# Four causal attention batches and a routed expert layer on one core: a later batch's projections by halves through the value banks, and the first batch's rotation half by half

## The chip, the cores and the metric

One core of a Trainium2 chip. The metric is the device time of one execution in microseconds (us); it is given as the median of three executions, and one further execution was taken with the hardware profiler.

## What is computed

```python
def _L0_attn_ref(x, Wq, Wk, Wv, Wo):            # x: (4, 1024, 128) float32, 16 heads of 8
    q, k, v = x @ Wq, x @ Wk, x @ Wv            # split into heads
    q, k = _apply_rope(q), _apply_rope(k)       # t * cos + t_rot * sin; t_rot swaps neighbours, with a sign
    scores = jnp.einsum('bhqd,bhkd->bhqk', q, k) / dk ** 0.5
    attn = _softmax(jnp.where(causal, scores, -jnp.inf))
    return (attn @ v, heads joined) @ Wo
x = _layernorm(x + _L0_attn_ref(x, Wq, Wk, Wv, Wo))
x = _layernorm(x + _L0_ffn_ref(x, Wr, W1, W2))  # top 2 of 8 experts, hidden width 512
```

## The kernel before, in words

Attention goes by 16 **units**: four batches of 1024 tokens, each in four groups of four heads (units 0 to 3 of a batch). A unit has 20 score steps "E" (6 for the first 512 queries, `E_HALF`, then 14 for the second 512), each of which fills a two-bank PSUM slot with transposed scores (line 965), from which ScalarE makes the exponentials (line 1164) that TensorE multiplies with the values into `opsum` (line 869). A softmax needs the row maxima first, so between the E steps of a unit stand the maxima steps "M" of the unit after it: TensorE makes the scores (line 936), VectorE reduces them (line 1265), "MT" turns the maxima (line 954), and a DMA writes them as two extra rows of the queries (line 733).

All these steps share a ring of three slots, `slot[0..2]`, in strict turn: a step is filled when the step three places earlier has been read. The other two PSUM banks are `opsum[0]` and `opsum[1]`, the value banks: the value products of the first 512 queries of a unit go to the one, those of the second 512 to the other, and ScalarE copies each out (line 1169, steps "C": bank 0 at step 8 of the unit, bank 1 at step 2 of the next). So bank 0 is idle from step 8 to the unit's end, and bank 1 in the first steps of the next unit.

The order is written by hand in Python: a dictionary from the E step's number to what follows it. `projection_plan` sets the next batch's projections, all in unit 2: "P" 0 turns x (line 889; ScalarE copies it to `xT`, line 1131), P 3 and P 1 are keys and queries (line 911), and P 5 the values (line 915). Each takes a ring slot for all 1024 tokens. Keys and queries are copied by ScalarE to `rest` or `tcos` (line 1140), GpSimd multiplies by the cosines (line 1522) and VectorE by the sines (line 1246), then VectorE swaps neighbours (line 1248); steps "G" add (GpSimd, line 674), cut off the high bits (VectorE, line 676) and subtract (GpSimd, line 679). "SK" steps bring the two parts by eight DMAs each into the stacks `stk` and `stq` of a head group (lines 703, 706; `early` holds the keys of groups 0 and 1), issued by SyncE in order with all other DMAs of the kernel. "V" lays the values out (line 1505). In unit 3, GpSimd scatters the rows of an earlier batch to the experts' lists ("S", line 1557); unit 0 has the output projection and layer norm, unit 1 the routing.

The first batch is projected in `steps_before`: x turned by four tiles at a time, then keys, swapped keys (`wkr`), queries (line 1078, into the value banks), swapped queries (`wqr`), each for all 1024 tokens; then `rotate` ("RO", lines 1215 to 1230) on VectorE by halves, with the DMAs of each half behind it ("SF", lines 721, 724), and then the values. Where TensorE would stand still, `keep_going` (line 846) multiplies the identity by itself: 7 at the start, 2 before the keys, `KEPT[0]` = 18 before the first maxima, and `KEPT[1]` = 2 in each of the first twelve maxima steps.

```python
    steps = [("P", 1, 0, m) for m in (0, 3, 4)] + [("PQ", 1, 0, 0), ("P", 1, 0, 2)] + turn(0) + fetch(0) + turn(1)
    steps += [("P", 1, 0, 5)] + fetch(1) + stack(1, 1) + laid(*range(NG))
```

## Time and profile before

| what | value |
|---|---|
| median of three executions | 823.52 us (823.11 to 824.66) |
| profiled execution, its own time | 822.8 us |
| span of the profiled execution | 821.1 us |
| busy: PE, DVE, ACT, POOL | 88%, 67%, 53%, 32% |
| mean granted TensorE clock | 0.949 of full speed |

The profile's engines are PE (TensorE matmul), PEld (its weight loads, beside PE), DVE (VectorE), ACT (ScalarE), POOL (GpSimd) and SP (SyncE). Times in rows are microseconds from the span's start. A float32 matmul appears as two records, so "x4" is two matmuls. "[3.40 <-DVE negm L1265]" behind a row says that the engine had stood idle for 3.40 us before it and that a VectorE instruction of line 1265 ended the wait. A line number is that of the kernel before.

### The profile page before, as it was taken

The numbers are of one execution on the slowest core, as the hardware profiler recorded it, in microseconds if no ns is written. First come the engines' busy times: TensorE is split into PE (matmuls) and PEld (weight loads), VectorE is DVE, ScalarE is ACT, GpSimd is POOL, SyncE is SP. The second block draws the span as 40 slices with busy tenths as digits, with TensorE's granted clock in tenths as the row PEclk, the third lists the DMA queues.
The fourth block names the chain that finished last, engine by engine and source line by source line (L and its number), as shares of the span: only waits on it lengthen the run. The fifth ranks groups of instructions, "written<-read, shape, count | busy, mean of one in ns | idle before, by whom it ended". The sixth has DMA issues, their size and how long they took to land.

```text
span 821.1 us, 19299 instructions
## 1 busy us (share of the span) xinstructions
...
## 2 busy tenths in 40 slices
...
DMA packets 45450, 49.02 MB, mean 60 GB/s; under 512 B 6992, under 2 KB 35664, under 8 KB 45360
## 3 DMA queue, kind: packets, MB, share of 16 engines
...
q8 instruction: 61, 1.00, 0.5%
...
## 4 chain that ended last, share of the span: by engine, by line
PE 66%; DVE 17%; ACT 8%; issue 3%; DMA 2%; SPq 2%; ACTq 1%; POOL 0%; POOLq 0%; DVEq 0%
PE opsum L869 14%; PE slot L965 11%; DVE negm L1265 9%; PE slot L936 8%; PE slot L1043 8%; ACT probs L1164 6%; PE slot L1058 5%; PE opsum L1058 4%; PE slot L911 2%; PE slot L982 2%; DVE tsin L1246 2%; PE slot L949 2%; SPq L706 2%; PE slot L976 2%; PE slot L915 1%
## 5 line engine op out<-in xcount | busy, mean ns | idle before, releaser
L1164 ACT ACTIVATE probs<-slot 128x1024 f32<-128x1024 f32 (+1 forms) x320 | 298.6, 939 | 245.0 <-PE slot L976 145.9
L1265 DVE TENSOR_REDUCE negm<-slot 128x2 f32<-128x1024 f32 (+2 forms) x320 | 353.7, 1117 | 108.4 <-PE slot L949 87.0
L869 PE MATMUL opsum<-probs,vaug 128*32 128x256 f32 (+3 forms) x2304 | 181.7, 399 | 2.4 <-ACT probs L1164 2.2
L1574 POOL DMA_INDIRECT y_rows<-xT,xins x78 | 82.1, 1053 | 111.8 <-DVE xT L1328 99.8
L965 PE MATMUL slot<-stq,stk 64*128 64x512 f32 (+3 forms) x384 | 78.4, 435 | 18.4 <-DVE negm L1265 17.5
L1043 PE MATMUL slot<-xinT,parts 128*128 128x128 f32 x624 | 85.8, 282 | 0.4 <-issue 0.2
L965 PE MATMUL slot<-stq,early 64*128 64x512 f32 (+3 forms) x384 | 79.1, 436 | 7.8 <-DVE negm L1265 4.7
L936 PE MATMUL slot<-early,stq 62*128 62x512 f32 (+3 forms) x384 | 74.3, 414 | 8.0 <-DVE negm L1265 4.4
L869 PEld LDWEIGHTS opsum<-probs,vaug 128*32 128x32 f32 x2304 | 49.8, 109 | 54.4 <-issue 41.3
L936 PE MATMUL slot<-stk,stq 62*128 62x512 f32 (+3 forms) x384 | 73.6, 409 | 6.9 <-DVE negm L1265 4.9
L1043 PEld LDWEIGHTS slot<-xinT,parts 128*128 128x128 f32 x624 | 78.5, 197 | 1.8 <-DVE xinT L1316 1.2
L965 PEld LDWEIGHTS slot<-stq,stk 64*128 64x128 f32 x384 | 34.6, 192 | 73.1 <-issue 39.9
L1184 ACT ACTIVATE parts<-slot 128x512 f32<-128x512 f32 x78 | 46.5, 596 | 50.7 <-PE slot L1043 50.3
L965 PEld LDWEIGHTS slot<-stq,early 64*128 64x128 f32 x384 | 34.3, 189 | 69.4 <-issue 42.3
L949 PE MATMUL slot<-maskb,pickb 64*128 64x128 bf16 (+2 forms) x768 | 56.5, 226 | 0.0
L1058 PE MATMUL slot<-w2s,parts 128*128 x312 | 44.2, 287 | 10.4 <-ACT parts L1184 9.6
L1117 ACT ACTIVATE parts<-w1s 128x512 f32 x78 | 49.1, 629 | 6.1 <-issue 3.0
L976 PE MATMUL slot<-pickb,maskb 64*128 64x64 bf16 (+1 forms) x768 | 49.1, 207 | 0.0
L936 PEld LDWEIGHTS slot<-stk,stq 62*128 62x128 f32 x384 | 34.6, 188 | 23.1 <-DVE negm L1265 10.3
L1328 DVE SCALAR_TENSOR_TENSOR xT<-slot,xins 128x128 f32<-128x128 f32 x39 | 13.7, 351 | 49.2 <-PE slot L1058 49.2
L1058 PEld LDWEIGHTS slot<-w2s,parts 128*128 128x128 f32 x312 | 40.1, 201 | 11.6 <-issue 11.5
L936 PEld LDWEIGHTS slot<-early,stq 62*128 62x128 f32 x384 | 35.5, 192 | 19.7 <-DVE negm L1265 9.8
...
## 6 DMA issues: line engine op xcount, KB each, us to landing
stq<-parts SPq DMA_DIRECT2D x116, 64.0 KB
...
stk<-parts SPq DMA_DIRECT2D x64, 64.0 KB
early<-parts SPq DMA_DIRECT2D x52, 64.0 KB
yk<-y_rows SPq DMA_DIRECT2D x6, 512.0 KB, 5.2
...
```

The lines of the kernel that those rows point to most:

```text
L869: mm = nc.tensor.matmul(opsum[half][32 * h:32 * h + 32, 512 - w + first:512 - w + last], vaug[g][:, j, h, :], probs[k % RING][:, bank, col ...
L936: mm = nc.tensor.matmul(ps[:, bank, col:col + keys], stq[g][rows, j, P * i:P * i + P].bitcast(F32R), stk[g][rows, j, 512 * part:512 * part ...
L949: mm = nc.tensor.matmul(on[:, :, keys - P + after:keys], pickb[rows, k, :], maskb[rows, k, after:].unsqueeze(1).to_broadcast([TILE_ROWS, p ...
L965: mm = nc.tensor.matmul(ps[:, bank, col:col + w], stk[g][rows, h // 2, P * j:P * j + P].bitcast(F32R), stq[g][rows, h // 2, 512 * half + 5 ...
L976: mm = nc.tensor.matmul(on[:, :, queries], maskb[rows, k, :], pickb[rows, k, queries].unsqueeze(1).to_broadcast([TILE_ROWS, pairs, TILE_RO ...
L1043: mm = nc.tensor.matmul(hid_ps[k % 2][:, P * c:P * c + P], w1e[k % SB][:, P * c:P * c + P], xinT[k % SB][:, :], start=True, stop=True, ski ...
L1058: mm = nc.tensor.matmul(y_ps[k % 2], hid[k % SB][:, P * c:P * c + P], w2s[:, bass.ds(e, 1), c, :], start=(c == 0), stop=(c == FC - 1))
L1117: nc.scalar.activation(w1e[k % SB], w1s[:, bass.ds(e, 1), :].rearrange("p e f -> p (e f)"), ACT.Copy).then_inc(w1_there, 1)
L1164: nc.scalar.activation(probs[m % RING][:, :, 0:wide], slot[s][:, :, 0:wide], ACT.Exp, scale=SCALE).then_inc(left[s], 1)
L1184: nc.scalar.activation(hid[(m - 2) % SB], hid_ps[m % 2], ACT.Relu).then_inc(hid_out, 1)
L1265: nc.vector.tensor_reduce(dst, src, AX.X, ALU.max, negate=True).then_inc(left[s], 1)
L1574: nc.gpsimd.indirect_dma_start(y_rows, bass.IndirectOffsetOnAxis(ap=xin[k % XB][:, D:D + 1].bitcast(U32), axis=0), y[k % YB], None).then_i ...
```

## The change

For batches 1 to 3:

- "P" steps go; "PH" steps stand in their place. They take no ring slot. Each handles 512 tokens in one value bank: 0 and 1 turn x, 2 and 3 are keys, 6 and 7 values, all in bank 0; 4 and 5 are queries, in bank 1. x and keys are moved from unit 2 to unit 1 (`keys_plan`), queries and values stay in unit 2 (`queries_plan`).
- VectorE multiplies keys and queries by the cosines and by the sines straight from the bank, 512 wide; ScalarE's copies of them (line 1140) and GpSimd's products (line 1522) go. The swap and the three G steps stay; both sums are now in `rest`.
- The scatters begin at step 11 of unit 2, not at step 9 of unit 3; the SK steps are spread anew, the last of them to step 6 of unit 0 in place of step 11. The DMA of the later batches' x goes from unit 1 step 11 to unit 0 step 14 (first batch).
- A value product into a bank waits until the last half in that bank has been read (`proj_left`).

For the first batch, "PF" does x, keys, swapped keys, queries, swapped queries of one half of the tokens, then of the other. The cosine and sine tables are loaded by halves; the DMA of `wq` goes ahead of that of the second half of x; the first values go behind the third maxima step ("VF"), into the value banks; all `keep_going` but the first 7 go. GpSimd clears `stq[1]` and the values' tiles behind its part of the rotation, no longer at the start.

```diff
-def projection_plan():
-    p = lambda *ms: [("P", 1, 0, m) for m in ms]
-    split = lambda which, i: [("G", 1, which, i)]
-    swap = lambda which: [("TC", 1, which, 0), ("W", 1, which, 0)]
-    return {0: p(0), 1: p(3), 2: swap(1), 3: split(1, 0), 5: p(1), 6: split(1, 1) + split(1, 2),
-            7: swap(0) + split(0, 0), 8: stack(0, 1), 10: p(5), 11: split(0, 1) + split(0, 2), 12: stack(0, 0), 14: stack(1, 1)}
...
-    s = lambda t: ("S", -1, 0, t)
+def project(db, *parts):
+    return [("PH", db, 0, i) for i in parts]
+def rotation(db, which):
+    return [("W", db, which, 0)], *([("G", db, which, i)] for i in range(SPLIT_STEPS))
+def keys_plan(db):
+    swap, add, high, low = rotation(db, 1)
+    return {9: project(db, 0), 10: project(db, 1), 12: project(db, 2), 14: project(db, 3), 16: swap + add, 18: high + low}
+def queries_plan(db):
+    swap, add, high, low = rotation(db, 0)
+    return {3: project(db, 4), 4: project(db, 5), 6: swap + add, 9: high + low, 10: project(db, 6), 12: project(db, 7)}
...
+    s = lambda t: ("S", db, 0, t)
     out = {at + t: [s(2 * t), s(2 * t + 1)] for t in range(8)}
-    out[at + 8] = [("F", -1, 0, 0)]
+    out[at + 8] = [("F", db, 0, 0)]
     return out
...
-    return (frame(0, 2, maxima_of(0, 3), merge(output_steps(0, 2, False), projection_plan()))
+    fetched = {1: stack(0, 1), 5: stack(1, 1), 11: stack(0, 0), 14: stack(1, 0)}
+    return (frame(0, 2, maxima_of(0, 3), merge(output_steps(0, 2, False), queries_plan(1), fetched, scatters(-1, 11)))
             + frame(0, 3, maxima_of(1, 0), merge(output_steps(0, 3, False), {
-                2: stack(1, 0), 6: laid(0), 7: laid(1), 8: laid(2), 11: stack(2, 1), 15: stack(2, 0)}, scatters(9))))
+                2: stack(2, 1), 5: stack(2, 0), 6: laid(0), 7: laid(1), 8: laid(2)})))
...
-    own = {3: stack(3, 1), 8: laid(3), 11: stack(3, 0)}
+    own = {3: stack(3, 1), 6: stack(3, 0), 8: laid(3)}
     return (frame(1, 0, maxima_of(1, 1), merge(output_steps(1, 0, False), end0, own))
-            + frame(1, 1, maxima_of(1, 2), merge(output_steps(1, 1, False), end1)))
+            + frame(1, 1, maxima_of(1, 2), merge(output_steps(1, 1, False), end1, keys_plan(2))))
...
-    steps = [("P", 1, 0, m) for m in (0, 3, 4)] + [("PQ", 1, 0, 0), ("P", 1, 0, 2)] + turn(0) + fetch(0) + turn(1)
-    steps += [("P", 1, 0, 5)] + fetch(1) + stack(1, 1) + laid(*range(NG))
+    steps = [("PF", 1, 0, half) for half in range(2)] + turn(0) + fetch(0) + turn(1) + fetch(1) + stack(1, 1)
-    extra = merge(output_steps(1, 0, True), {2: stack(2, 1), 9: stack(2, 0), 12: stack(3, 1)})
-    steps += first[:M_HALF + LEAD] + stack(1, 0)
+    extra = merge(output_steps(1, 0, True), {2: stack(2, 1), 9: stack(2, 0), 12: stack(3, 1), 14: [("IN", 0, 0, 0)]})
+    steps += first[:3] + [("VF", 1, 0, 0)] + laid(*range(NG)) + first[3:M_HALF + LEAD] + stack(1, 0)
...
-    steps += frame(1, 1, maxima_of(1, 2), merge(output_steps(1, 1, False), {2: stack(3, 0), 11: [("IN", 0, 0, 0)], 14: [("IN", 0, 0, 2)], 17: [("IN", 0, 0, 1)]}))
+    steps += frame(1, 1, maxima_of(1, 2), merge(output_steps(1, 1, False), keys_plan(2),
+                                                   {2: stack(3, 0), 14: [("IN", 0, 0, 2)], 17: [("IN", 0, 0, 1)]}))
...
+            def project_first(half):
+                cols = slice(512 * half, 512 * half + 512)
+                pe.wait_ge(x_half_in if half else x_in, 16)
+                for t in range(4):
+                    mm = nc.tensor.transpose(slot[0][:, half, P * t:P * t + P], xall[:, 4 * half + t, :], ident[:, :])
+                mm.then_inc(x_first, 1)
+                pe.wait_ge(xT_first, half + 1)
+                for ready, n, w, bank in ((wk_in, 16, wk, slot[1][:, half, :]), (wrot_k, 2, wkr, slot[2][:, half, :]),
+                                          (wq_in, 16, wq, opsum[half][:, :]), (wrot_q, 2, wqr, slot[0][:, half, :])):
+                    if half == 0:
+                        pe.wait_ge(ready, n)
+                    nc.tensor.matmul(bank, w[:, :], xT[:, cols], start=True, stop=True, skip_group_check=True
+                                     ).then_inc(proj_first, 1)
...
                     pe.wait_ge(osb_done, 2 * u + 1 + half)
+                    if in_bank[half]:
+                        pe.wait_ge(proj_left[half], in_bank[half])
...
+            def project_half(b, bb, i):
+                bank, half = int(i in (4, 5)), i % 2
+                u = NG * b + (1 if i < 4 else 2)
+                pe.wait_ge(osb_done, 2 + 2 * u + 1 - bank)
+                if in_bank[bank]:
+                    pe.wait_ge(proj_left[bank], in_bank[bank])
+                if i == 0 and bb == 1:
+                    pe.wait_ge(x_rest_in, 16)
+                if i == 0 and bb == 1:
+                    pe.wait_ge(w_in, 32)
+                if i < 2:
+                    for t in range(4):
+                        mm = nc.tensor.transpose(opsum[0][:, P * t:P * t + P], xall[:, NT * bb + 4 * half + t, :], ident[:, :])
+                elif i < 6:
+                    mm = nc.tensor.matmul(opsum[bank][:, :], (wk if i < 4 else wq)[:, :], xT[:, 512 * half:512 * half + 512],
+                                          start=True, stop=True, skip_group_check=True)
+                else:
+                    for t in range(4):
+                        mm = nc.tensor.matmul(opsum[0][:, P * t:P * t + P], xT[:, 512 * half + P * t:512 * half + P * t + P],
+                                              wv[:, :], start=True, stop=True, skip_group_check=True)
+                mm.then_inc(proj_made, 1)
+                in_bank[bank] += 1
...
                         pairs = len(heads) // 2
...
-            for dst, src in ((cosT, cos), (sinT, sin)):
-                act.dma_start(dst[:, :], src).then_inc(tables_in, 16)
+            for half in range(2):
+                cols = slice(512 * half, 512 * half + 512)
+                for dst, src in ((cosT, cos), (sinT, sin)):
+                    act.dma_start(dst[:, cols], src[:, cols]).then_inc(tables_in[half], 16)
...
+                    if kind == "PH" and b + db < B and m not in (2, 3, 4, 5):
+                        act.wait_ge(proj_made, 8 * (b + db - 1) + m + 1)
+                        half = m % 2
+                        if m < 2:
+                            copied = xT[:, 512 * half:512 * half + 512]
+                            act.wait_ge(vaug_done, NG * (b + db))
+                            copied = vraw[:, 4 * half:4 * half + 4, :].rearrange("p a c -> p (a c)")
+                        nc.scalar.activation(copied, opsum[0][:, :], ACT.Copy).then_inc(proj_left[0], 1)
...
+                    if kind == "PH" and b + db < B and m in (2, 3, 4, 5):
+                        bb, keys, half = b + db, m < 4, m % 2
+                        cols = slice(512 * half, 512 * half + 512)
+                        dve.wait_ge(proj_made, 8 * (bb - 1) + m + 1)
+                        if half == 0 and bb == 1 and keys:
+                        elif half == 0:
+                            dve.wait_ge(split_chain, SPLIT_STEPS * (2 * bb - (3 if keys else 2)) + 1)
+                        bank = opsum[0 if keys else 1]
+                        nc.vector.tensor_tensor(tcos[:, cols], bank[:, :], cosT[:, cols], ALU.mult).then_inc(tcos_made, 1)
+                        nc.vector.tensor_tensor(tsin[:, cols], bank[:, :], sinT[:, cols], ALU.mult
+                                                ).then_inc(proj_left[0 if keys else 1], 1)
+                    if kind == "W" and b + db < B:
+                        dve.wait_ge(proj_left[1 - g], 6 * (b + db - 1) + 4 if g else 2 * (b + db))
                         nc.vector.stream_shuffle(tsin[:, :], tsin[:, :], [i ^ 1 for i in range(32)]).then_inc(swapped, 1)
-                    if kind == "G" and m == 1:
+                    if kind == "G" and m == 1 and b + db < B:
```

**VectorE, the projections of batch 1** (in program order, the kernel before and then the change; `L1265` and `L1284` are the maxima, `L1246` the product with the sines; `L1261` and `L1262` are those with cosines and sines from a value bank, `L1267` is the swap). Before, unit 2:

```order
L1275 COPY mrow<-slot 32x128
L1265 TENSOR_REDUCE negm<-slot 128x4 x2
L1265 TENSOR_REDUCE negm<-slot 128x2
L1246 TENSOR_TENSOR tsin<-rest,sinT 128x1024
L1248 STREAM_SHUFFLE tsin<-tsin 128x1024
L1265 TENSOR_REDUCE negm<-slot 128x2 x2
L1280 RECIPROCAL rsum<-slot 128x16
```

The change, unit 1:

```order
L1284 TENSOR_REDUCE negm<-slot 128x2 x2
L1261 TENSOR_TENSOR tcos<-opsum,cosT 128x512
L1262 TENSOR_TENSOR tsin<-opsum,sinT 128x512
L1284 TENSOR_REDUCE negm<-slot 128x2 x2
L1261 TENSOR_TENSOR tcos<-opsum,cosT 128x512
L1262 TENSOR_TENSOR tsin<-opsum,sinT 128x512
L1284 TENSOR_REDUCE negm<-slot 128x2 x2
L1267 STREAM_SHUFFLE tsin<-tsin 128x1024
L1284 TENSOR_REDUCE negm<-slot 128x2 x2
L684 TENSOR_SCALAR parts<-rest 128x1024
L1284 TENSOR_REDUCE negm<-slot 128x2
```

One product of 1024 columns and a swap in a row have become four products of 512 in two pairs and a swap, with two maxima between any two of them.

**TensorE from the program's start to the first maxima step** (`L846` and `L854` are `keep_going`; `L936` and `L960` are maxima scores). Before:

```order
L846 MATMUL slot<-ident 128x128 x7
L889 MATMUL slot<-ident,xall 128x128 x8
L846 MATMUL slot<-ident 128x128 x2
L911 MATMUL slot<-xT,wk 128x512 x2
L911 MATMUL slot<-xT,wkr 128x512 x2
L1078 MATMUL opsum<-xT,wq 128x512 x2
L911 MATMUL slot<-xT,wqr 128x512 x2
L915 MATMUL slot<-wv,xT 128x128 x8
L846 MATMUL slot<-ident 128x128 x18
L936 MATMUL slot<-early,stq 128x128 x4
L846 MATMUL opsum<-ident 128x128 x2
```

The change:

```order
L854 MATMUL slot<-ident 128x128 x7
L865 MATMUL slot<-ident,xall 128x128 x4
L872 MATMUL slot<-xT,wk 128x512
L872 MATMUL slot<-xT,wkr 128x512
L872 MATMUL opsum<-xT,wq 128x512
L872 MATMUL slot<-xT,wqr 128x512
L865 MATMUL slot<-ident,xall 128x128 x4
L872 MATMUL slot<-xT,wk 128x512
L872 MATMUL slot<-xT,wkr 128x512
L872 MATMUL opsum<-xT,wq 128x512
L872 MATMUL slot<-xT,wqr 128x512
L960 MATMUL slot<-early,stq 128x128 x4
```

All eight projections of keys and queries now go half by half, and the values and 18 identity products no longer stand ahead of the first maxima step.

**SyncE from batch 0 unit 2 to batch 1 unit 0** (`L703` and `L711` bring keys, `L706` and `L714` queries, `L733` and `L741` the maxima rows). Before:

```order
L733 DMA stq<-mrow 2x4x128 x8
L703 DMA early<-parts 16x1x1024 x8
L706 DMA stq<-parts 16x1x1024 x8
L703 DMA early<-parts 16x1x1024 x8
L733 DMA stq<-mrow 2x4x128 x4
L706 DMA stq<-parts 16x1x1024 x8
L733 DMA stq<-mrow 2x4x128 x4
L703 DMA stk<-parts 16x1x1024 x8
L706 DMA stq<-parts 16x1x1024 x8
L733 DMA stq<-mrow 2x4x128 x4
L703 DMA stk<-parts 16x1x1024 x8
L733 DMA stq<-mrow 2x4x128 x4
```

The change:

```order
L741 DMA stq<-mrow 2x4x128 x4
L711 DMA early<-parts 16x1x1024 x16
L741 DMA stq<-mrow 2x4x128 x4
L714 DMA stq<-parts 16x1x1024 x16
L741 DMA stq<-mrow 2x4x128 x4
L711 DMA stk<-parts 16x1x1024 x8
L714 DMA stq<-parts 16x1x1024 x8
L741 DMA stq<-mrow 2x4x128 x8
L711 DMA stk<-parts 16x1x1024 x8
L714 DMA stq<-parts 16x1x1024 x8
```

The keys of groups 0 and 1 stand together ahead of one set of maxima rows, and both groups' queries behind it: four sets of eight in unit 2, where there were three.

## Rows read from the trace of the kernel before

**Rows 1.** Windows: length, busy us of each engine (instructions), PEclk, DMA share, GB/s.

```profile
90.04:169.84 79.80, 69.22 (x732) 35.70 (x724) 57.69 (x71) 43.23 (x50) 15.32 (x9) 0.94 0.37 86
123.95:169.84 45.89, 38.01 (x376) 19.72 (x374) 33.31 (x40) 21.82 (x26) 14.88 (x9) 0.89 0.18 36
169.84:200.39 30.55, 29.00 (x354) 14.36 (x346) 24.42 (x32) 19.55 (x24) 0.00 (x0) 1.00 0.28 54
200.39:239.15 38.76, 35.90 (x402) 20.10 (x394) 28.61 (x43) 22.68 (x28) 8.74 (x6) 1.00 0.16 30
239.15:320.37 81.22, 69.90 (x734) 35.59 (x726) 61.04 (x91) 43.45 (x49) 21.62 (x31) 0.94 0.11 22
389.93:470.74 80.81, 69.48 (x734) 35.22 (x726) 61.02 (x90) 43.34 (x50) 21.81 (x31) 0.95 0.11 22
540.62:574.10 33.48, 30.51 (x356) 14.84 (x348) 27.91 (x50) 19.75 (x24) 15.30 (x32) 0.98 0.09 23
```

**Rows 2.** Timeline, batch 0 unit 2: start, us, engine, line, what.

```profile
118.09 1.09 PE L889 MATMUL slot<-ident,xall 128*128 128x128 f32 x8
...
120.34 1.96 PE L911 MATMUL slot<-xT,wk 128*128 128x512 f32 x4 [0.18 <-ACT xT L1131]
...
123.69 3.33 DVE L1246 TENSOR_TENSOR tsin<-rest,sinT 128x1024 f32<-128x1024 f32 x1
...
129.23 0.79 PE L965 MATMUL slot<-stq,stk 64*128 64x256 f32 x4 [3.40 <-DVE negm L1265]
...
132.89 3.50 PE L911 MATMUL slot<-xT,wq 128*128 128x512 f32 x4
...
136.97 1.23 DVE L1265 TENSOR_REDUCE negm<-slot 128x2 f32<-128x1024 f32 x1 [5.05 <-PE slot L949]
```

**Rows 3.** Groups of instructions by line, whole span: busy us, mean ns, idle before.

```profile
L1265 DVE TENSOR_REDUCE negm<-slot 128x2 f32<-128x1024 f32 (+2 forms) x320 | 353.7, 1117 | 108.4 <-PE slot L949 87.0 <-PE slot L936 16.2
...
L1248 DVE STREAM_SHUFFLE tsin<-tsin 128x1024 f32<-128x1024 f32 x6 | 7.8, 1304 | 0.0
...
L1215 DVE TENSOR_TENSOR tcos<-opsum,cosT 128x512 f32<-128x512 f32 x2 | 1.4, 691 | 1.0 <-PE slot L911 0.9
...
L676 DVE TENSOR_SCALAR parts<-rest 128x1024 uint32<-128x1024 uint32 x3 | 2.1, 684 | 0.0
```

**Rows 4.** Timeline, end of unit 2: queries' DMAs, and the first maxima behind them.

```profile
155.77 5.69 SPq L706 DMA_DIRECT2D stq<-parts  x8
...
163.95 0.44 PE L936 MATMUL slot<-early,stq 62*128 62x128 f32 x4 [0.79 <-DMA stq<-parts]
```

**Rows 5.** Timeline, the first 31 us.

```profile
6.56 0.60 ACT L1126 ACTIVATE xT<-slot 128x512 f32<-128x512 f32 x1 [3.43 <-PE slot L889]
...
12.44 0.69 DVE L1215 TENSOR_TENSOR tcos<-slot,cosT 128x512 f32<-128x512 f32 x1 [5.79 <-PE slot L911]
...
15.00 3.15 SPq L721 DMA_DIRECT2D early<-parts  x4
...
19.10 2.82 SPq L724 DMA_DIRECT2D stq<-parts  x4
...
20.65 3.78 PE L915 MATMUL slot<-wv,xT 128*128 128x128 f32 x16 [4.87 <-DVEq L1221]
...
24.23 5.39 PE L846 MATMUL slot<-ident 128*128 128x128 f32 x36
...
29.55 0.44 PE L936 MATMUL slot<-early,stq 62*128 62x128 f32 x4
...
30.94 0.69 DVE L1265 TENSOR_REDUCE negm<-slot 128x4 f32<-128x512 f32 x1 [5.55 <-PE slot L949]
```

**Rows 6.** Windows behind the first projections, columns as in Rows 1.

```profile
16.00:20.00 4.00, 0.00 (x0) 0.00 (x0) 3.76 (x7) 0.00 (x0) 0.36 (x1) 0.99 0.36 66
20.00:24.00 4.00, 3.35 (x15) 3.35 (x16) 3.35 (x6) 0.00 (x0) 1.28 (x1) 0.50 0.39 74
```

**Rows 7.** DMA issues of the first 50 us: size, median us to landing.

```profile
sinT<-in_sin_dram ACTq DMA_DIRECT2D x1, 512.0 KB, 5.7
```

196 lines of the change are left out of this document (68 added, 128 removed).

## The prediction, made before the changed kernel ran

> **What bounds the kernel now.** I began with windows cut at the moments when ScalarE copies a unit's second value bank out (line 1169, at 90.04, 123.95, 169.84 us and so on), since one such copy stands in each unit [rows 1]. A plain unit, batch 0 unit 3, takes 30.55 us with PE busy for 29.00 and DVE for 24.42 of it: TensorE is the bound there, and its granted clock is 1.00. Unit 2, which has the projections, takes 45.89 us with PE busy for 38.01 only and the clock at 0.89. The pair of unit 1 and unit 2 takes 79.80, 81.22 and 80.81 us in the three batches that project a next one. In the last batch nothing is projected: its unit 1 takes 33.48 us. So the same pair without projections would be 30.55 + 30.55 = 61.1 us in batch 0 (its unit 1 has no routing), and 33.48 + 30.55 = 64.0 in the other two. What projections cost now is 18.7, 17.2 and 16.8, together **52.7 us**. The reader should see that this is far more than TensorE's own work in them.
>
> The timeline of unit 2 shows why [rows 2]. TensorE's work is small: turning x 1.09 us, keys 1.96. But a projection holds one of three ring slots until it has been copied, and VectorE's product with the sines (3.33 us) and the swap (1.30 [rows 3]) stand in one piece in front of the next maxima. TensorE then waits 3.40 us for a maxima slot; the queries run at half clock (3.50 for what took 1.96), and VectorE in turn waits 5.05 us behind them. The bound here is neither engine but the turn-taking.
>
> Last I read the start [rows 5]. VectorE rotates the first half only at 12.44, when whole projections are done. The values run at 20.65, the identity products from 24.23 to 29.62, and the first maxima scores start at 29.55, their reduction at 30.94.
>
> **The change: later batches.** TensorE's work stays what it is: 1.09 + 1.96 + 1.96 for x, keys and queries [rows 2], and for the values sixteen records, 3.78 us at half clock in the start [rows 5, 6], so 1.9 at full: 6.9 us a batch. VectorE gets eight products of 512 columns from a bank at 0.69 us, 5.5, two swaps at 1.30, 2.6, and two cuts at 0.68, 1.4 [rows 3]: 9.5 us. ScalarE's copies of keys and queries go, GpSimd's cosine products too; in unit 2 they are busy for 21.82 and 14.88 us of 45.89 [rows 1], so I cost and credit them at nothing. If ScalarE's half copies came late, the next half in the same bank would wait, some 0.6 us each.
>
> How the 6.9 and the 9.5 us add up isn't in the trace, so I bound it. At best VectorE's part lies wholly beside TensorE's: 7 us a batch. At worst every piece is in series: 16.4. Between them are two readings. (a) By pieces: x and values cost TensorE alone, 3.0; keys and queries cost the longer of 1.96 and four products, 2.76, so 5.5; a swap stops the maxima for 1.30, of which some 0.4 is VectorE's slack in a step (a plain unit has 30.55 - 24.42 = 6.1 us of it over 20 steps, 0.3 each), so 0.9 twice; each cut 0.3. That is 10.9. (b) By a unit that also has additional work: batch 1 unit 0 with the output projection and norm takes 38.76 us against 30.55, for 6.9 us more PE and 4.2 more DVE [rows 1], which is 8.2 us for the same TensorE work but half of VectorE's. I take **10 us a batch**, 30 in all. Gain: 52.7 - 30 = **22.7 us**; by the bounds, 3.5 to 31.7.
>
> The waits it adds. A value product waits for the last half in its bank: keys' last half is at step 14, its products done long before bank 0 is wanted at the next unit's step 3, nothing. VectorE's cut of the keys at step 18 waits for GpSimd's sum, begun at 16: GpSimd's nine instructions in unit 2 take 14.88 us [rows 1], six of them wide, so up to 2.5 each, and two steps are 3 us. Behind the cut stand maxima; half a microsecond of waiting there is inside my 10. Values are laid in unit 3 behind the 16 scatters begun at unit 2's step 11; nothing needs them before the next batch's unit 0, so that costs nothing. Queries are complete about step 11.5 of unit 2. The DMAs of group 0 took from 155.77 to 163.95, 8.2 us, until the maxima behind them could start, which then had waited 0.79 [rows 4]. At 1.7 us a step they land at step 16.5, about 5 us ahead of unit 3's first maxima. That stall goes, and what is late next is VectorE again.
>
> On copying, the page "VectorE: DVE Perf Modes" of the Trainium skill (Rules for kernel authors) speaks against this change: an elementwise result of a matmul either runs at the one-element rate from PSUM or is copied to SBUF first if much is done with it. If a bank's product were no faster than the 3.33 us for 1024 columns from SBUF, VectorE would get 13.3 us of products a batch and not 5.5, and this part would gain up to 23 us less. The rows say otherwise: 0.69 us for 512 columns from a bank is 1.38 for 1024 [rows 2, 3].
>
> **The change: the start.** x's first half is in `xT` at 7.16 [rows 5]. A projection of 512 columns is 0.86 (half of 1.96 less the contention), so keys are there at 8.1 and swapped keys at 8.9. The tables: the whole sine table landed a median 5.7 us after an issue near 1.3 [rows 7], so their first halves don't hold it. From VectorE's first product to the keys' DMAs were 2.56 us (12.44 to 15.00), to the queries' 6.66 (19.10); 0.9 of this was a wait for projections that now lie ready. So: start 8.2, keys' DMAs 10.9, queries' DMAs 14.1, 5.0 earlier. The second half follows on VectorE without a gap, both its query products read at 18.2, the whole done at 20.2. The DMAs, 2.8 us of issue and about 2.5 to land, are in at 19.5. First maxima scores 19.5, first reduction 20.5 against 30.94: 10.4 earlier. To give back: the values, now behind the third maxima, are 1.9 to 3.8 us of TensorE of which three reductions of 0.7 to 1.2 cover most, 0.4; and TensorE idle from 15.4 to 19.5. Its idle stretch before the values, 16 to 20.65, was followed by a granted clock of 0.50 [rows 6]. At that level a maxima step is about 1.4 us against a reduction's 1.12 [rows 3]; over one such stretch of 7 us I take 1.0. The 24 identity products inside the first twelve steps fill time in which VectorE reduces; without them nothing is gained or lost as long as the clock stays. GpSimd's clearing of the values' tiles moves behind its rotation; the first value product is some 20 us later, so nothing for that. Gain **9.0 us** (5 to 11).
>
> Sum: 822.8 - 22.7 - 9.0 = 791.1 for the profiled execution. The median of the runs lies 0.7 above that execution, so **791.8 us**.
>
> **The rivals.** A change under 0.2%, 1.6 us, is what a measurement of this kernel can't tell from none.
>
> *In series.* VectorE's eight pieces each stop the maxima, and TensorE can't run ahead, since an E step needs the slot that the maxima before it leave. For it: at 129.23 the wait of 3.40 is nearly the whole of what VectorE did between. Against: unit 0 above. 3.5 us gained there, 7 at the start: 812.
>
> *Cold start.* The identity products were what kept TensorE at 2.4 GHz: without them the clock falls at 20 us and stays at 1.2, since TensorE waits on VectorE in each maxima step. Thirteen steps at 0.3 more, then some units' steps: 4 of the 9 us are lost, 796. The Trainium skill, "TensorE: Matmul & The Clock Gate" (Why this matters for your kernels), says to keep TensorE from idling between bursts, which is this rival. The trace agrees in one place: 0.50 after the idle stretch [rows 6].
>
> *All hidden.* 7 us a batch and 11 at the start: 780.
>
> *SyncE's order, the slower side.* Unit 2 now has four sets of eight loads (5.7 us each) and two of maxima rows in one queue, 28 of some 35 us. If group 0's queries are issued more than 5 us later than I have them, since the keys' sets ahead wait for GpSimd's difference, TensorE waits at unit 3's first maxima. To eat 31.7 us over three batches it must be 5 + 10.6 = 15.6 us late each time; 20 us late would give 791.8 + 45 = 837. For it: the queue is fuller than before. Against: keys are cut a whole unit earlier.
>
> **How the numbers follow.** Forecast 0.52, cold start 0.15, in series 0.17, all hidden 0.10, the queue 0.03, and 0.03 for losses of several kinds that leave it near 822. My range is 780 to 806: it takes in hidden, forecast and cold start, and the half of the series case in which only some pieces are in series. Faster by over 0.2%: 0.95; within: 0.02; slower: 0.03.
>
> **What would show it.** In the new profile: first reduction near 20.5 us; pairs of units 1 and 2 at 71, 74 and 74 us; unit 2 under 37; no wait of 3 us for a maxima slot; products of 0.69; group 0's queries landed before unit 3's first maxima. I am wrong if a pair takes over 77 us, if TensorE shows waits on VectorE of over 1 us behind each pair of products, or if the clock lies at 0.50 between 27 and 40 us.

## The result, and the profile after

| kernel | median of its runs, us | ratio to the kernel before (95%) |
|---|---|---|
| before | 823.42 (819.61 to 825.96) | 1 |
| after | 817.67 (811.36 to 821.86) | 0.9927 (0.990 to 0.9955) |

The change gains 6 us, 0.7%, where 31.7 were forecast, and 817.7 lies outside the range of 780 to 806. The profiled execution of the changed kernel took 815.27 us (span 813.5), its mean granted clock is 0.929 where it was 0.949. Its runs spread over 10.5 us, those of the kernel before over 6.3. Here and below the medians are of all runs, while the ratios leave out single runs that lie more than 1.5% above the fastest of their kernel, so the two don't always order the kernels alike (e2 and r0_after).

The same cuts as in [rows 1], at the copies of the second value bank, unit by unit. The columns are length, busy us of PE, PEld, DVE, ACT and POOL (instructions), PEclk, DMA share and GB/s; the rows are units 1, 2, 3 of batch 0, units 0, 1, 2 of batches 1 and 2 (unit 3 of batches 1 and 2 is left out), and unit 0 of batch 3.

```profile
81.25:121.13 39.88, 34.29 (x366) 16.99 (x358) 29.40 (x39) 20.58 (x25) 4.69 (x2) 0.91 0.36 98
121.13:157.99 36.86, 34.38 (x374) 17.30 (x366) 28.49 (x39) 20.83 (x26) 5.86 (x5) 0.95 0.27 52
157.99:188.55 30.56, 29.02 (x354) 14.36 (x346) 24.40 (x32) 19.54 (x23) 0.00 (x0) 1.00 0.19 38
188.55:230.73 42.18, 39.67 (x398) 22.27 (x394) 28.93 (x44) 22.71 (x28) 8.74 (x6) 0.88 0.14 27
230.73:274.77 44.04, 38.00 (x368) 18.01 (x360) 32.92 (x58) 20.76 (x25) 9.31 (x22) 0.84 0.04 7
274.77:311.77 37.00, 34.51 (x374) 17.35 (x366) 28.58 (x39) 20.83 (x26) 20.21 (x18) 0.95 0.32 80
...
342.34:382.93 40.59, 37.73 (x398) 21.09 (x394) 28.84 (x44) 22.67 (x28) 8.75 (x6) 0.94 0.15 29
382.93:424.83 41.90, 35.66 (x368) 17.14 (x360) 32.72 (x57) 20.77 (x26) 9.32 (x22) 0.90 0.04 7
424.83:461.68 36.85, 34.36 (x374) 17.23 (x366) 28.45 (x39) 20.82 (x25) 20.15 (x18) 0.95 0.33 80
...
492.53:533.11 40.58, 37.71 (x398) 21.09 (x394) 28.84 (x44) 22.67 (x28) 8.73 (x6) 0.94 0.14 28
```

The span is 7.6 us shorter, and three places make it up. The first cut is at 81.25 and not at 90.04: the **start** gives 8.8. The **pairs** of units 1 and 2 take 76.7, 81.0 and 78.8 us, 236.5 together, where [rows 1] have 241.8: 5.3 us and not 22.7. Unit 2 is about as forecast, 36.9 to 37.0. It is unit 1 that is too long: 39.88, against 33.9 before (123.95 - 90.04), with the turning of x and the keys now in it. And **units 0** of batches 1 to 3, which the change hardly touches, take 42.18, 40.59 and 40.58, together 123.4, where they took 116.8 (38.76 [rows 1], 38.97 and 39.06): 6.6 us lost. There VectorE and ScalarE are about as busy as before (28.93 and 22.71 against 28.61 and 22.68 in batch 1); in batch 1 PE is busy for 39.67 us in place of 35.90, at a granted clock of 0.88 in place of 1.00.

The timeline of unit 1's end, batch 0, VectorE, GpSimd and TensorE (start, us, engine, line; in brackets idle before it, and what ended it):

```profile
107.31 2.36 POOL L682 TENSOR_TENSOR rest<-tcos,tsin 128x1024 f32<-128x1024 f32 x1 [63.43 <-DVE tsin L1267]
...
109.81 0.69 DVE L684 TENSOR_SCALAR parts<-rest 128x1024 uint32<-128x1024 uint32 x1 [0.44 <-POOL rest L682]
...
110.41 1.22 DVE L1284 TENSOR_REDUCE negm<-slot 128x2 f32<-128x1024 f32 x1
110.58 2.34 POOL L687 TENSOR_TENSOR parts<-rest,parts 128x1024 f32<-128x1024 f32 x1 [0.91 <-DVE parts L684]
111.67 1.28 DVE L1386 TENSOR_TENSOR negm<-negm 128x16 f32<-128x16 f32 x1
112.98 0.17 DVE L1389 TENSOR_SCALAR mparts<-negm 128x16 uint32<-128x16 uint32 x1
113.19 0.18 DVE L1392 TENSOR_TENSOR mparts<-negm,mparts 128x16 f32<-128x16 f32 x1
...
113.51 0.37 PE L976 MATMUL slot<-ident,mparts 128*32 128x128 f32 x1 [3.35 <-DVE mparts L1392]
...
113.82 2.15 PE L903 MATMUL opsum<-probs,vaug 128*32 128x192 f32 x24
```

Read it backwards. TensorE waits 3.35 us at the transposition of unit 1's last maxima (3.40 in the other two batches; the kernel before waited about 1.1 there). What it waits for is a chain on VectorE: the cut of the keys (line 684), which itself waited 0.44 for GpSimd's sum and ran 0.69; the last reduction; then a halving of 32 numbers a partition that takes 1.28 us, while GpSimd's difference runs beside it. The granted clock falls to 0.50 at 111.5, 1.3 us after TensorE began to wait, and stays there for 6.8 us, to 118.3: the 24 product records behind the wait take 2.15 us, where they take 1.18 at full clock (e3 below).

### The profile page after: what moved, and what is told of

Its sections match the earlier page's. It is cut to its first block, busy times and chain, and to the rows that moved or that the text cites. A ratio compares the mean times of both kernels' runs of the same rounds, so it can differ in the third digit from the quotient of the medians.

```text
span 813.5 us, 19142 instructions
## 1 busy us (share of the span) xinstructions
PE 719.5 (88%) x7212; PEld 444.3 (55%) x7212; DVE 551.3 (68%) x945; ACT 433.2 (53%) x546; POOL 251.9 (31%) x297
## 4 chain that ended last, share of the span: by engine, by line
PE 67%; DVE 20%; ACT 7%; issue 2%; DMA 2%; POOL 1%; ACTq 1%; POOLq 0%; SPq 0%; DVEq 0%
PE opsum L903 16%; PE slot L987 12%; DVE negm L1284 11%; PE slot L960 9%; PE slot L1065 8%; ACT probs L1183 5%; PE slot L1080 5%; PE opsum L1080 4%; PE slot L971 2%; PE slot L1004 2%; PE slot L998 2%; PE opsum L927 1%; PE slot L1031 1%; PE slot L1018 1%; DVE tsin L1267 1%
## 5 line engine op out<-in xcount | busy, mean ns | idle before, releaser
L1284 DVE TENSOR_REDUCE negm<-slot 128x2 f32<-128x1024 f32 (+2 forms) x320 | 353.3, 1116 | 90.3 <-PE slot L971 67.8
L903 PE MATMUL opsum<-probs,vaug 128*32 128x256 f32 (+3 forms) x2304 | 189.3, 415 | 2.3 <-ACT probs L1183 2.2
L987 PE MATMUL slot<-stq,early 64*128 64x512 f32 (+3 forms) x384 | 81.0, 446 | 10.6 <-DVE negm L1284 7.9
L960 PE MATMUL slot<-early,stq 62*128 62x512 f32 (+3 forms) x384 | 76.0, 424 | 11.2 <-DMA stq<-parts 5.7
L960 PE MATMUL slot<-stk,stq 62*128 62x512 f32 (+3 forms) x384 | 77.3, 431 | 7.4 <-DVE negm L1284 6.3
L971 PE MATMUL slot<-maskb,pickb 64*128 64x128 bf16 (+2 forms) x768 | 60.0, 238 | 0.0
L682 POOL TENSOR_TENSOR rest<-tcos,tsin 128x1024 f32<-128x1024 f32 x6 | 14.1, 2356 | 135.5 <-DVE tsin L1267 135.5
L960 PEld LDWEIGHTS slot<-stk,stq 62*128 62x128 f32 x384 | 37.2, 203 | 24.2 <-DVE negm L1284 11.7
L960 PEld LDWEIGHTS slot<-early,stq 62*128 62x128 f32 x384 | 36.3, 197 | 24.5 <-DVE negm L1284 11.8
L1347 DVE SCALAR_TENSOR_TENSOR xT<-slot,xins 128x128 f32<-128x128 f32 x39 | 13.7, 351 | 48.7 <-PE slot L1080 48.3
```

The lines of the kernel that those rows point to most:

```text
L903: mm = nc.tensor.matmul(opsum[half][32 * h:32 * h + 32, 512 - w + first:512 - w + last], vaug[g][:, j, h, :], probs[k % RING][:, bank, col ...
L960: mm = nc.tensor.matmul(ps[:, bank, col:col + keys], stq[g][rows, j, P * i:P * i + P].bitcast(F32R), stk[g][rows, j, 512 * part:512 * part ...
L971: mm = nc.tensor.matmul(on[:, :, keys - P + after:keys], pickb[rows, k, :], maskb[rows, k, after:].unsqueeze(1).to_broadcast([TILE_ROWS, p ...
L987: mm = nc.tensor.matmul(ps[:, bank, col:col + w], stk[g][rows, h // 2, P * j:P * j + P].bitcast(F32R), stq[g][rows, h // 2, 512 * half + 5 ...
L1284: nc.vector.tensor_reduce(dst, src, AX.X, ALU.max, negate=True).then_inc(left[s], 1)
```

## The experiments

Each kernel is compared with runs of the kernel before on the same chip. "The theory" is: the cut at step 18 stands where nothing covers it, directly ahead of the transposition that TensorE is waiting for, and costs a stall and then TensorE's clock. The rival is *in series*: VectorE's pieces cost the same wherever they stand.

| run | median, us | ratio (95%) |
|---|---|---|
| r0_after, the measure for e1 to e3 | 820.28 | 0.9968 (0.9944 to 0.9992) |
| e1_cut_later | 794.05 | 0.9649 (0.9608 to 0.9690) |
| e2_difference_later | 821.67 | 0.9922 (0.9878 to 0.9965) |
| e3_warm_turn | 810.49 | 0.9814 (0.9770 to 0.9859) |
| e4_difference_waits | 813.23 | 0.9877 (0.9844 to 0.9911) |
| f1_warm_start | 800.52 | 0.9719 (0.9689 to 0.9749) |
| f2_warm_units | 796.87 | 0.9663 (0.9640 to 0.9686) |
| f3_warm_both | 799.49 | 0.9688 (0.9660 to 0.9716) |
| r1_cut_later, e1 again | 795.52 | 0.9647 (0.9589 to 0.9705) |
| g1_values_cleared_later | 804.59 | 0.9767 (0.9717 to 0.9817) |
| g2_values_cleared_sooner | 795.46 | 0.9616 (0.9564 to 0.9668) |
| p1_before_5_later | 822.63 | 0.9971 (0.9935 to 1.0007) |
| p2_cut_later_5_later | 801.80 | 0.9690 (0.9639 to 0.9740) |
| r2_after, the measure for q1 and q2 | 821.77 | 0.9936 (0.9899 to 0.9972) |
| q1_unit3_0_9_longer | 812.39 | 0.9824 (0.9763 to 0.9885) |
| q2_unit3_2_1_longer | 814.07 | 0.9848 (0.9777 to 0.9919) |
| p3_before_unit3_2_1_longer | 840.19 | 1.0179 (1.0120 to 1.0237) |

### The turn from unit 1 to unit 2

r0_after. 

> The changed kernel as it is, beside the three variants of it that run on the same chip, as their measure. It took 0.9927 of the kernel before (interval 0.990 to 0.9955). Both theories expect the same of it: 0.990 to 0.996, some 817 us, PE idle 3.3 to 3.4 us before the first transposition of a unit 1's last maxima (group 2, second half), and a granted clock of 0.5 for about 7 us behind it.

It was as expected but for the ratio, just above the range given.

**e1.** The cut and the difference leave step 18 of unit 1 for step 1 of unit 2.

```diff
-    return {9: project(db, 0), 10: project(db, 1), 12: project(db, 2), 14: project(db, 3), 16: swap + add, 18: high + low}
+    return {9: project(db, 0), 10: project(db, 1), 12: project(db, 2), 14: project(db, 3), 16: swap + add}
...
+    late = {1: rotation(1, 1)[2] + rotation(1, 1)[3]}
...
```

> Moves VectorE's cut of the keys and GpSimd's difference from step 18 of unit 1 to step 1 of unit 2, in each of the three batches. Theory (the turn from unit 1 to unit 2: the cut waits for GpSimd's sum and the difference slows the last halving of the maxima, so that TensorE idles and then its clock falls): PE's idle time before the transposition goes from 3.4 to about 1.1 us, the second product copies run at 1.2 us and not 2.15, and the time falls by 3 x (2.3 + 2.8) = 15 us against the changed kernel, to about 802 (ratio 0.974 to the kernel before). Rival (in series: every piece of VectorE's stops the maxima wherever it stands): the same work at another step costs the same, so within 2 us of the changed kernel, 817; unit 2 grows by what unit 1 gives.

26 us less than r0_after, more than the theory asked. The same place in its timeline (its line numbers are one higher):

```profile
107.76 3.47 DVE L1285 TENSOR_REDUCE negm<-slot 128x2 f32<-128x1024 f32 x3
...
111.27 0.18 DVE L1387 TENSOR_TENSOR negm<-negm 128x16 f32<-128x16 f32 x1
...
112.01 0.27 PE L977 MATMUL slot<-ident,mparts 128*32 128x128 f32 x1 [1.10 <-DVE mparts L1393]
```

Three reductions in one piece, a halving of 0.18 and a wait of 1.10. The windows of units 1 and 2, batch by batch:

```profile
82.02:119.11 37.09, 33.81 (x366) 16.81 (x358) 27.67 (x38) 20.49 (x26) 3.06 (x2) 0.95 0.35 99
119.11:154.41 35.30, 32.78 (x374) 16.80 (x366) 28.71 (x40) 20.84 (x25) 7.52 (x6) 1.00 0.32 61
...
226.26:263.78 37.52, 33.88 (x368) 16.09 (x360) 31.02 (x57) 20.75 (x25) 7.67 (x22) 0.97 0.01 3
263.78:299.11 35.33, 32.82 (x374) 16.82 (x366) 28.74 (x40) 20.85 (x26) 21.02 (x18) 1.00 0.37 88
...
368.87:405.45 36.58, 32.66 (x368) 16.05 (x360) 31.09 (x59) 20.76 (x26) 7.69 (x22) 1.00 0.01 3
405.45:442.23 36.78, 34.28 (x374) 17.33 (x366) 29.07 (x40) 20.85 (x26) 21.62 (x19) 0.95 0.36 86
```

The pairs are 72.4, 72.9 and 73.4 us, 218.6 in all, 18 less than in the changed kernel. (The rest of the 26 lies in places that it doesn't touch, below.) Unit 2 took the cut in and still became shorter by 1.5 in two batches, since the clock stays up. *In series* has fallen: the same work one step further on cost nothing. Of the clock one expectation missed: the product records still took 2.15 us in batch 0, as a spell of low clock began at 112.3, but it lasted 3.4 us and not 6.8. In r1_cut_later, the same kernel on another chip, the waits are 1.10 again and the pairs 72.4, 76.6 and 72.9 us: the long one is batch 1's unit 1 (41.32 us at a granted clock of 0.80), into which a spell of low clock runs from the unit 0 ahead of it.

**e2 and e4** were to part the cut from the difference. e2 leaves the cut and only plans the difference a step later.

> Leaves VectorE's cut of the keys at step 18 and moves only GpSimd's difference to step 1 of unit 2. If GpSimd's instruction at the same time is what makes VectorE's last halving (32 elements a partition) take 1.28 us, it takes 0.18 here, and the idle time before the transposition falls from 3.4 to about 2.3 us; whether the clock still falls after an idle time of 2.3 us is open: if it does, 3 x 1.1 = 3 us are gained (814), if not, 3 x 3.9 = 12 us (805). If the long halving is not GpSimd's doing it stays at 1.28, idle 3.4, and the time 817.

It tells nothing: GpSimd has nothing to wait for between the two places and ran the difference at 110.08, at the same moment. A step number moves an instruction only against what its own queue waits for. e4 makes GpSimd wait:

```diff
+                        if g and m == 2:
+                            pool.wait_ge(max_split, 2 * (NG * (b + db - 1) + 2) + 2)
                         split_step(pool, nc.gpsimd, b + db, g, m)
```

> The changed kernel, with GpSimd's difference (parts less its high part) held back until VectorE has split a unit 1's last maxima; VectorE's cut stays at step 18. It tells what the cut does from what the difference does. If the difference beside it is what makes VectorE's last halving take 1.28 us, that takes 0.18 here, and TensorE's idle time before the transposition falls from 3.40 to about 2.3 us; the cut alone (0.43 of waiting and 0.69 of work) is what is left above the 1.10 of the kernel with the cut moved. Time: 3 us less than the changed kernel where the clock still falls behind 2.3 us of idle time (817), up to 12 less where it doesn't (808). If the halving stays at 1.28, its length is not GpSimd's doing, and nothing changes (820).

```profile
111.23 0.69 DVE L684 TENSOR_SCALAR parts<-rest 128x1024 uint32<-128x1024 uint32 x1 [0.43 <-POOL rest L682]
...
113.09 0.17 DVE L1386 TENSOR_TENSOR negm<-negm 128x16 f32<-128x16 f32 x1
...
113.76 2.36 POOL L687 TENSOR_TENSOR parts<-rest,parts 128x1024 f32<-128x1024 f32 x1 [2.67 <-DVE mparts L1392]
...
113.83 0.37 PE L976 MATMUL slot<-ident,mparts 128*32 128x128 f32 x1 [2.24 <-DVE mparts L1392]
```

So the wait of 3.35 is 1.10 that was there in the kernel before and in e1, 1.11 of difference beside the halving, and 1.14 of cut (0.43 of waiting, 0.69 of work). The clock still fell at the wait of 2.24 us, and at the 2.31 and 2.29 of the other two batches. The time fell by 0.9% against r0_after, on another chip.

**e3** leaves all of VectorE's work in place and keeps TensorE occupied in the wait:

```diff
+WARM = 10
...
                 elif kind == "MT":
+                    if (g, m) == (2, 1):
+                        for i in range(WARM):
+                            nc.tensor.matmul(ps[:, 1, P * (i % 4):P * (i % 4) + P], ident[:, :], ident[:, :],
+                                             start=True, stop=True, skip_group_check=True)
```

> The changed kernel with ten products of the identity matrix on TensorE in the idle time at the end of each unit 1, in the slot that the transposition already holds, ahead of its wait. VectorE's and GpSimd's work stays where it is. Theory (2.3 us of stall and about 2.8 us of lost clock are two separate costs): the wait of the transposition for VectorE stays, the granted clock behind it stays at 1.0, the product copies take 1.2 us and not 2.15, and the time falls by 3 x 2.8 = 8 us, to 809 (ratio 0.983). Rival (the clock follows something else, or is no cost of its own because VectorE's work bounds that stretch): within 2 us of the changed kernel, 817.

```profile
112.24 2.50 PE L978 MATMUL slot<-ident 128*128 128x128 f32 x20
...
115.56 0.28 PE L981 MATMUL slot<-ident,mparts 128*32 128x128 f32 x1 [0.83 <-DVE mparts L1397]
...
115.82 1.18 PE L904 MATMUL opsum<-probs,vaug 128*32 128x192 f32 x24
```

10 us less than r0_after, as expected, and the products are at 1.18: the stall and the clock are two costs. Units 2 take 35.4, 35.3 and 35.3 us in place of 36.8 to 36.9. The profiled executions of e3 and e1 lie 18.2 us apart: 8.9 in the pairs (227.5 against 218.6), of which the stalls are 3 x 2.25 = 6.8, 5.4 in units 0 (126.1 against 120.7) and 3.6 in batch 3's unit 1 (36.9 against 33.3), which has no projections in any of these kernels; the rest is small and of both signs. Units 0 and batch 3's unit 1 have to be explained. That they don't go with the edit shows in the changed kernel itself: its batch 3's unit 1 took 33.38 us in the first profile and 36.87 in r0_after's, its units 0 together 123.4 and 125.0.

### Units 0: the instant, not the work

e3's units 0 still took 42.0 us each. Their rows are those of the kernel before, idle times included (0.86 at the first of three places, 0.54, 0.68), only slower. Three attempts went wide. f2 puts five identity products ahead of unit 0's first routing product, and seven ahead of the transposition at unit 1's end, on top of e1.

> The kernel with keys' cut and difference moved (794 us), with five products of the identity matrix ahead of the first routing product of each unit 0 (it waits 0.68 us for ScalarE's copy) and seven ahead of the transposition at the end of each unit 1 (it waits 1.10 us), in the slot that each holds. If these idle times start the two spells of low clock, of 10 us in unit 0 of batch 1 and of 3.4 us at the end of batch 0's unit 1, those spells go, unit 0 of batches 1 to 3 take 38.8 us each (41.3, 38.8 and 40.6 without), and the time falls by 3 to 5 us, to 790. If the clock follows the place of these idle times against something outside the kernel, the spells are only elsewhere, and the time is within 2 us of 794.

Units 0 took 39.9, 39.9 and 40.0: the long spells in them go, but the five products cost 1.1 us each time, and the time (796.9) is that of e1 and r1. p1 and p2 put twelve more products at the very start.

> The kernel before, with twelve more products of the identity matrix at its very start, so that everything runs some 5 us later. Question: are unit 0's 38.8, 39.0 and 39.1 us a property of the kernel before (and the changed kernel's 42.2, 40.6 and 40.6 a cost of the change), or do they depend on where its idle times fall in time? If they are the kernel's, units 0 stay at 38.8 to 39.1 and the time is 823.8 + 5.3 = 829. If on the instant, some units 0 take 40.5 to 42 with the same rows and a spell of low clock in them, and the time is 829 plus or minus up to 5.

> The same delay ahead of the kernel with the cut moved. Everything 5 us later: 794 + 5.3 = 799 if the clock's spells belong to the kernel; spells at other units (not in batch 1's unit 0 and batch 3's unit 0, as now) and 796 to 804 if they depend on the instant.

p1 moved nothing: the start is not TensorE's, the first value copy came at 69.39 (69.53 before). It doesn't answer its question. p2 moved its first copy by 1.5 us only (62.09 against 60.56 in r1_cut_later) and took 6 us more than r1. In its profiled execution, at 809.36 us the longest of its six, units 0 took 42.1, 41.3 and 42.5 us, so the spells were not gone from batches 1 and 3 as expected. And r1 itself, the same kernel as e1, took 42.1, 41.3 and 38.8 us for its units 0 where e1 took 41.3, 38.8 and 40.6. That suggested a controlled shift: identity products in step 10 of each unit 3, four (q1) or nine (q2), and nothing else.

```diff
+                if kind == "E" and g == 3 and m == 10:
+                    for i in range(DELAY):
+                        nc.tensor.matmul(ps[:, 1, P * (i % 4):P * (i % 4) + P], ident[:, :], ident[:, :],
+                                         start=True, stop=True, skip_group_check=True)
```

> The changed kernel with four products of the identity matrix (0.9 us of TensorE) in step 10 of each unit 3, so that each unit 0 starts 0.9 us later than its batch's turn leaves it; nothing else is touched. If units 0 of batches 1 to 3 are slower because of the instant at which they start, they take 38.8 to 39.1 us each here, as in the kernel before (by where their starts lie against the other spells of low clock in the fourteen profiles so far, that is the place without one), and the time falls by 8 to 9 us and rises by 3 x 0.9: 811 to 814. If they are slower because of the work that the change puts elsewhere, they stay at 40.6 to 42.2 and the time rises to 820 to 823.

> The same with nine products (2.1 us). If the instant decides, this shift overshoots: units 0 take 41.2 us each with 8 us at the low clock, as in other profiles with that start, and the time is 818 + 3 x 2.1, less 1, that is 822 to 825. If it is that more products keep the clock up, units 0 are as short as with four, 38.8 to 39.1, and the time is 815 to 818.

Units 0 of batches 1, 2 and 3 in q1, then one of the three of q2, which are alike (39.08, 39.07, 39.07):

```profile
189.91:232.45 42.54, 40.03 (x398) 22.58 (x394) 28.94 (x44) 22.72 (x27) 8.74 (x6) 0.87 0.14 27
342.88:384.93 42.05, 39.54 (x398) 22.24 (x394) 28.94 (x44) 22.72 (x27) 8.74 (x6) 0.88 0.14 28
497.44:536.21 38.77, 35.92 (x402) 20.11 (x394) 28.61 (x43) 22.68 (x28) 8.73 (x6) 1.00 0.15 29
```

```profile
189.30:228.38 39.08, 36.25 (x398) 20.50 (x394) 28.84 (x44) 22.68 (x28) 8.74 (x6) 0.98 0.15 29
```

Both kernels do more on TensorE than r2_after, and their medians are 9 and 8 us lower (the interval of q2 still overlaps with r2's). But my expectations hold in part only. In q1 one unit 0 of three was short; q2, where I had put 41.2 us, has all three short, as its other reading had it (products keep the clock up). That reading doesn't explain q1's 42.54, 42.05 and 38.77 behind the same four products. Nor was the clock kept up in q2, it fell later: in batch 1 it is at 0.50 from 226.4 to 240.1, only the last 2 us of unit 0, and the unit 1 behind takes 45.29 us (44.16 in r2_after). The test that parts them is to do the same to the kernel before, whose units 0 had been short in its own profile and in p1's.

> The kernel before with nine products of the identity matrix (2.1 us of TensorE) in step 10 of each unit 3. If the instant at which unit 0 starts decides, that shift puts the starts of units 0 where the changed kernel's were long: they take 41 to 42.5 us in batches 1 and 2 (38.8 and 39.0 without), with 8 to 11 us at the low clock, and the time is 824 + 6.3 + some 6 = 836. If units 0 are long because of what the change does elsewhere, they stay at 38.8 to 39.1 here and the time is 824 + 6.3 = 830 or, where the products save a spell, less.

```profile
202.10:244.11 42.01, 39.51 (x398) 22.26 (x394) 28.93 (x44) 22.70 (x27) 8.74 (x6) 0.89 0.14 27
359.23:401.31 42.08, 39.57 (x398) 22.25 (x394) 28.93 (x44) 22.71 (x27) 8.75 (x6) 0.88 0.14 27
516.59:557.15 40.56, 37.70 (x398) 21.07 (x394) 28.86 (x44) 22.66 (x27) 8.73 (x6) 0.94 0.15 28
```

With 2.1 us more work in units 3 (they start units 0 some 1.8 us later) the kernel before shows the lengths that the changed kernel's units 0 have (42.18, 40.59 and 40.58 there), and runs 1.8% slower, 16 us. The profiled executions lie 14.3 us apart; its four longer units 3 are 7.3 of that and its units 0 are 7.9 (124.7 against 116.8). The place of the low clock agrees too: in batch 1's unit 0 it is at 0.50 from 32.4 us behind the unit's start, for 13.6 us (234.5 to 248.1), and in the changed kernel from 32.1 us, for 13.7 (220.7 to 234.4). The same holds over all profiles here. 51 units 0 of either kernel have no added products inside: they take 38.8 to 39.1 us where the clock doesn't fall, or only in the last 2 us; 41.1 to 42.5 where it is low for 10 to 14 us, beginning 31.7 to 33.5 us into the unit; and 40.6 where it is low for 3.4 us and again at the very end.

So the 6.6 us that units 0 lost are not the work that the change puts elsewhere: all that the change shifts ahead of them makes them start at other instants, and the clock falls inside them, where in the profiled executions of the kernel before it did so at most in the last 2 us. The turn from unit 1 to unit 2 alone isn't what decides it, since e1, e3 and r1 mended that and still had units 0 of 120.7 to 126.1 us. Which instants are the bad ones I had only from comparing profiles: of the eight units 0 of q1, q2 and p3 that the expectations placed, three came as placed.

### The start

f1 and f3 give back identity products to the start (30 in the idle time ahead of the first maxima, two at each maxima step from the ninth on), f1 on e1, f3 on f2.

> The kernel with keys' cut and difference moved (794 us), with the products of the identity matrix given back to the start: 30 in TensorE's idle time of 4.7 us before the first maxima, and two ahead of each maxima step from the ninth on. Cold start as a rival (without these products the clock falls, at 20 us and at 34 us for 10 us): the granted clock stays at 1.0 from 16 to 50 us and the first copy of a value bank starts 3 to 4 us sooner than 61.1, total 790 to 791. If the start is bound by VectorE's reductions and the queries' DMAs, the clock costs nothing there: the first copy stays within 1 us of 61, total 793 to 795.

> Both sets of identity products on top of the moved cut and difference: the version that would be the best if both help. If they add up, 786 to 788 us; if neither does anything, 794.

Both are slower than e1. The 30 products took 6.86 us, more than the idle time of 4.7 that they were to fill, the first maxima started at 23.91 in place of 20.28, and the later ones, 1.2 us a pair at the low clock, stood between the maxima steps; the first copy came at 66.9 (61.1 in e1). How the delay divides between the two wasn't measured. In f1 the clock still went to 0.50 from 31.4 to 41.7 and from 45.1 to 62.2. So this doesn't measure the *cold start* by itself; it shows that such products don't pay here.

g1 and g2 go after a row that I hadn't forecast. In the changed kernel VectorE's last cut of the first rotation took 3.00 us, the one before it 0.43:

```profile
18.76 3.61 POOL L1483 MEMSET vaug<- 128x1024 f32 x4
...
19.65 3.00 DVE L1237 TENSOR_SCALAR parts<-rest 128x512 uint32<-128x512 uint32 x1
...
19.97 0.69 PE L960 MATMUL slot<-early,stq 62*128 62x128 f32 x4 [4.65 <-DMA stq<-parts]
...
23.30 1.82 DVE L1284 TENSOR_REDUCE negm<-slot 128x4 f32<-128x512 f32 x2
```

> The kernel with the cut moved, with GpSimd's clearing of the values' tiles (3.61 us beside VectorE's last rotation) held back until VectorE has done the whole rotation. If that clearing is what makes VectorE's last cut of the queries take 3.00 us where the one before took 0.43, the cut takes 0.43 here, the first reduction starts near 21.0 and not 23.6, and up to 2.5 us are gained at the first value copy (61.1 before), of which queries' DMAs and the values behind the third maxima may hide a part: 791.5 to 794. If the 3.00 us have another cause, they stay and so does the time.

The cut took 0.43 and the first reduction started at 20.93, as expected; and the kernel became 9 us slower than r1_cut_later, with its first copy at 66.9 in place of 60.6. GpSimd's next clearings now ran some 3 us sooner, into VectorE's split of the first maxima:

```profile
29.20 1.80 POOL L1466 MEMSET stq<- 128x2048 f32 x1
30.94 1.80 POOL L519 MEMSET stk<- 128x2048 f32 x1
32.68 1.80 POOL L1466 MEMSET stq<- 128x2048 f32 x1
34.43 1.80 POOL L519 MEMSET stk<- 128x2048 f32 x1
```

```profile
29.87 6.39 DVE L1390 TENSOR_SCALAR mparts<-negm 128x16 uint32<-128x16 uint32 x1
```

An instruction of 0.17 us took 6.39, until the last of the four clearings was done. g2 clears the values' tiles before the second half of the rotation, and lays the values behind the first split.

> The kernel with the cut moved (794 to 796 us), with GpSimd's clearing of the values' tiles right behind its first clearing of queries, some 14 to 18 us, where VectorE only multiplies from banks, and with the laying of the values held until VectorE has split its first maxima. VectorE's last cut of the queries takes 0.43 us (3.00 without), that of the keys' second half may wait 0.4, the first reduction starts near 21.2, the split stays at 0.17, and the first value copy starts 1.5 to 2.5 us sooner than 60.6 to 61.1: 792 to 794. If VectorE's products are held up by the clearing as well, the second half of the rotation comes 2 to 4 us later and the time is 797.

In its profiled execution, at 808.92 us the longest of its seven, the last cut is at 0.43 and the split at 0.17, but a cut ahead of them took 2.15:

```profile
14.23 1.80 POOL L1466 MEMSET stq<- 128x2048 f32 x1
15.05 2.15 DVE L1238 TENSOR_SCALAR parts<-rest 128x512 uint32<-128x512 uint32 x1
15.97 3.90 POOL L1484 MEMSET vaug<- 128x1024 f32 x4
```

Its time can't be told from that of e1 and r1: 0.9616 against 0.9649 and 0.9647, with intervals that overlap.

## Why the prediction was wrong

**The start: right in sum.** Forecast 9.0; the first value copy came 9.2 earlier (60.29 against 69.53), the first cut 8.8. The queries' DMAs began at 14.94 (forecast 14.1) and the first maxima's scores at 19.97 (19.5). The first reduction was at 23.30 and not at 20.5, which goes with the 3.00 us of the cut: in g1, with the cut at 0.43, it was at 20.93. What that delay cost was not separated; the start gained its 9 us all the same.

**Unit 2: right.** 36.9 to 37.0 us, no wait of 3 us for a maxima slot, products of 0.69 and 0.68 us, and the stall of 0.79 at unit 3's first maxima is gone, since queries' DMAs began at 137.97 and not at 155.77 [rows 4]. The rival *SyncE's order* has nothing for it.

**Products from a bank: right in size, read wrongly.** I compared 1.38 us for 1024 columns from a bank with 3.33 from SBUF. But the 3.33 wasn't SBUF's rate: other products of 1024 columns with both operands in SBUF took 1.22 us in the kernel before. GpSimd's product with the cosines ran beside it:

```profile
123.51 2.42 POOL L1522 TENSOR_TENSOR tcos<-rest,cosT 128x1024 f32<-128x1024 f32 x1 [85.19 <-ACT rest L1140]
...
L1359 DVE TENSOR_TENSOR yk<-yk,vraw 128x1024 f32<-128x1024 f32 x3 | 3.7, 1220 | 0.2 <-POOL vraw L1568 0.2
```

VectorE's product ended 1.1 us after GpSimd's (127.0 against 125.9), and the queries' one, 2.28 us long, 1.1 us after GpSimd's difference (143.4 against 142.3). By these rows what the banks saved VectorE is the waiting beside GpSimd, and a cost of the same kind came back at step 18. No run here moves that product by itself.

**10 us a batch: right for the work, wrong for the place.** This is the step that failed: the pairs gained 5.3 us and not 22.7. With the 6.6 us of units 0, below, that is the whole gap between the forecast and the profile. In the sum the cut stood as "each cut 0.3", and the wait behind GpSimd's sum as "half a microsecond ... inside my 10". The wait was 0.44, as forecast. But I priced both by VectorE's slack in an ordinary step, and step 18 is no ordinary step: the last reduction, the halving and the split of unit 1 come behind it, and TensorE waits for them. There each microsecond of VectorE counts in full, and two terms were missing: GpSimd's difference beside the halving (1.1 us), and the clock. With the cut one step later, in e1, the pairs are 72.4, 72.9 and 73.4 (forecast 71, 74 and 74), their extra over units without projections 29.5 us (forecast 30), the gain in them 23.2 (forecast 22.7); in r1, with low clock in one unit 1, the gain is 19.9. The kernel takes 794 to 796.

**The clock: missing as a price.** I asked of it only at the start. At unit 1's end it costs more than the stall: e3 gains 10 us with the stalls of 6.8 in place. Over the runs of the changed kernel the time goes with the clock: 811.36 us at 0.931, 821.86 at 0.919. The Trainium skill, "TensorE: Matmul & The Clock Gate" (Why this matters for your kernels), advises against idle gaps between bursts; the trace agrees at unit 1's end, where full speed went with 3.35 us of idle time and, in e3, stayed with 0.83. But it went with 2.24 as well (e4), with 1.10 in batch 0 of e1, and in units 0 with no idle time over 0.87.

**Units 0: 6.6 us that no step of mine could have priced** from one profile, since that profile showed them only at one start. I took them as fixed. Where the price of a unit depends on its instant, the measured unit is a sample: 38.8 to 42.5 us here.

**The rivals.** *In series* lies near the time measured (812; its own terms, 3.5 and 7, give 813), and is wrong in its reason, as e1 shows: its nearness is luck. Of *cold start* the low clock did come (33.0 to 43.2 us), and the start still gained what was forecast (my line on the clock between 27 and 40 us was met); how much of it a warm clock would add was not separated. My line "wrong if a pair takes over 77 us" was met in two batches of three; "over 1 us of waiting behind each pair of products" was not.
